# Start-up of a graph attention kernel: weights over two queues, four warm-up transposes fewer, a transpose moved, three loads moved

### Which function is being tuned?

```python
# x [64,128,256], adj [64,128,128], nodemask [64,128], f32; layernorm over the last axis
def att(X, adj, mask, Wqk, Wv):
    q, k = jnp.split(X @ Wqk, 2, axis=-1)
    v = X @ Wv
    agg = jnp.einsum('bij,bjd->bid', adj, k * mask[:, :, None])
    w = 1/16 * mask * jnp.einsum('bid,bid->bi', q, agg)
    return jax.nn.softmax(w, axis=1)[:, :, None] * v
def conv(x, adj, W, b):
    H = (adj != 0).astype(x.dtype)
    w = adj.reshape(N, -1)[:, :C]                  # first row of adj
    Dn = 1 / einsum('nce,ne->nc', H, w)            # 0 where the sum is 0
    Be = 1 / H.sum(axis=1)
    m = Be[:, :, None] * einsum('nce,nch->neh', H, x @ W.T)
    return Dn[:, :, None] * einsum('nce,neh->nch', H, m) + b
x = layernorm(x + att(x, adj, nodemask, Wqk, Wv))
h = layer_norm(relu(conv(x, adj, W1, b1)), gamma, beta)
out = layernorm(x + conv(h, adj, W2, b2) + x)
```

### What was edited?

The second half (key part) of the query and key weights is loaded by SyncE's queue ahead of the first x^T, the first half stays on ScalarE's. The warm-up has 16 transposes in place of 20. The first group's probability transpose stands before the fourth V product in place of after it. The return of the first group's degrees is issued before the second group's adjacency, mask, b2 and x, in place of after them.

```diff
             first = Group(0, 0)
+            sp.dma_start(wqk_raw[:, 1], wqk_t[:, 1]).then_inc(s["wqk_loaded"], 16)
             load_xt(first)
             load_at(first)
             load_am(first)
...
             load_xt(Group(0, 1))
             load_at(Group(0, 1))
+            spread_dn(first)
             load_am(Group(0, 1))
             sp.dma_start(b2_rows[:], b2.partition_broadcast(P)).then_inc(s["b2_loaded"], 16)
             load_x(Group(0, 1))
-            spread_dn(first)
...
-                for i in range(20):
+                for i in range(16):
...
-                pe.wait_ge(s["wqk_loaded"], 16)
+                pe.wait_ge(s["wqk_loaded"], 32)
...
             w_transpose(first)
-            v_product(first, (1, 2, 3), xt_first)
+            v_product(first, (1, 2), xt_first)
             p_transpose(first)
+            v_product(first, (3,), xt_first)
             w2_beta()
...
-            act.dma_start(wqk_raw, wqk_t).then_inc(s["wqk_loaded"], 16)
+            act.dma_start(wqk_raw[:, 0], wqk_t[:, 0]).then_inc(s["wqk_loaded"], 16)
             act.dma_start(wv_raw, wv).then_inc(s["wv_loaded"], 16)
```

### What did one profiled run look like?

One profiled execution on the slowest core, in us unless ns is written; L12 is line 12 of the kernel. 1 busy time (PEld: TensorE's weight loads), 2 busy tenths in 40 slices (PEclk: granted clock), 3 DMA queues, 4 the chain that ended last, 5 costly groups with the idle time before them and its releaser, 6 DMA issues. The chain is left out here.

```text
span 406.5 us, 8049 instructions
## 1 busy us (share of the span) xinstructions
PE 393.7 (97%) x2696; PEld 356.7 (88%) x2696; DVE 335.2 (82%) x1103; ACT 283.5 (70%) x499; POOL 217.0 (53%) x200
## 2 busy tenths in 40 slices
PE   8999999999999999999999999999999999999991
PEld 7888889999898999999899998988999898999770
DVE  2477898897989889798988979897897989887884
ACT  3549575868859496785949688694868859585564
POOL 0834556565555656565565656455565555644132
PEclk9999999999999999999999999999999999999998
DMA  8832406161441616044161613317150441410004
GB/s 258 303 78 34 175 3 207 54 165 49 93 161 54 207 53 194 27 102 147 54 206 55 182 46 100 141 54 206 54 188 20 100 160 54 155 54 27 2 0 156
DMA packets 19633, 44.50 MB, mean 109 GB/s; under 512 B 4356, under 2 KB 4740, under 8 KB 19588
## 3 DMA queue, kind: packets, MB, share of 16 engines
q1 hardware_dynamic: 19016, 42.94, 32.7%
q10 hardware_dynamic: 576, 1.05, 0.7%
HBM read 35.56 MB, written 8.42 MB: 108 GB/s over the span
## 5 line engine op out<-in xcount | busy, mean ns | idle before, releaser
L276 PE MATMUL ps<-w_hi,h_lo 128*128 128x258 f32 x256 | 73.4, 287 | 0.0
L276 PE MATMUL ps<-w_lo,h_hi 128*128 128x256 f32 x256 | 72.5, 283 | 0.0
L276 PE MATMUL ps<-w_hi,h_hi 128*128 128x258 f32 x256 | 72.2, 282 | 0.0
L1024 POOL TENSOR_TENSOR q<-sq 128x512 f32<-128x512 f32 x31 | 43.1, 1389 | 40.5 <-ACT sq L532 40.5
L525 ACT ACTIVATE h<-ps,vec_cols 128x512 f32<-128x512 f32 x64 | 43.8, 684 | 14.5 <-PE ps L276 13.8
L276 PE MATMUL ps<-zt_hi,w_lo 128*128 128x512 f32 x128 | 53.3, 416 | 0.0
L1013 POOL TENSOR_TENSOR u_lo<-u,u_hi 128x512 fp32r<-128x512 f32 x28 | 36.0, 1285 | 28.6 <-ACT u_hi L539 24.9
L276 PE MATMUL ps<-zt_hi,w_hi 128*128 128x512 f32 x128 | 50.5, 394 | 0.0
L276 PE MATMUL ps<-zt_lo,w_hi 128*128 128x512 f32 x128 | 50.3, 393 | 0.0
L555 ACT ACTIVATE x<-r,nmr,rstd 128x256 f32<-128x256 f32 x64 | 33.3, 591 | 23.6 <-DVE nmr L736 23.6
L276 PEld LDWEIGHTS ps<-w_hi,h_lo 128*128 128x128 f32 x256 | 48.6, 190 | 0.0
(11 more groups left out here) (131 smaller groups left out, 1112.6 us busy)
## 6 DMA issues: line engine op xcount, KB each, us to landing
xt_in<-in_xt SPq DMA_DIRECT2D x16, 512.0 KB, 7.7
x_in<-in_x SPq DMA_DIRECT2D x16, 512.0 KB, 7.2
out_x<-y SPq DMA_DIRECT2D x15, 512.0 KB, 2.6
at_in<-in_adj_t SPq DMA_DIRECT2D x16, 256.0 KB, 5.4
a_in<-in_adj SPq DMA_DIRECT2D x16, 256.0 KB, 5.4
mask_in<-in_nodemask SPq DMA_DIRECT2D x16, 256.0 KB, 6.1
dn_rows<-dn_dram SPq DMA_DIRECT2D x16, 256.0 KB, 4.8
f<-in_w_t SPq DMA_DIRECT2D x2, 512.0 KB, 9.4
```

What stands on the lines that cost most here:

```text
L276: mm = nc.tensor.matmul(o if low is None or b == 0 else low, w[a], m[b], start=first and j == 0, stop=last and j == 2)
L1024: Q.tensor_tensor(q1[:, half, :], sq[:, 2 * half, :], sq[:, 2 * half + 1, :], ALU.add).then_inc(s["q1_ready"], 1)
```

### What were the times without the change?

| what | value |
|---|---|
| time, median of 3 | 407.39 us (407.33 to 407.48) |
| profiled execution's own time / its span | 408.26 us / 406.5 us |
| TensorE busy | 393.7 us, 97% of the span |
| VectorE, ScalarE, GpSimd busy | 335.2, 283.5, 217.0 us |
| granted TensorE clock, mean | 0.996 |
| 20 warm-up transposes | from 1.51 us, 4.53 us together |
| TensorE's idle time ahead of `m_product`, ended by the load of its weights | 0.36 us |
| idle ahead of the first `g_product` (for rr), and of the first `w_transpose` (for w_col) | 0.26 and 0.47 us |

### Did it help?

The kernel needs nearly the same time, 0.34% more.

The changed kernel takes 408.57 us (median of 7 runs, 408.37 to 409.21), the kernel before 407.39 us beside it: 1.18 us more, ratio 1.0034, 95% interval 1.0023 to 1.0046. The profiled execution took 409.09 us, with a span of 407.3 us. TensorE is busy 392.0 us (96%), 1.7 us less than before: four transposes are gone, and idle time has come in.

A forecast was written before the change was run, and what follows sets the result against it. The prediction took TensorE, busy 97% of the span, to bound the kernel. It summed 407.4 + 0.5 (late start chain) + 0.3 (moved transpose), less about 0.1, to 408.1 us, range 407.0 to 409.0.

The forecast's parts named there:

- the first mechanism: At the start, 256 KB of weights ahead of x^T land it 0.66 us later; first projection slips about 0.5 us.
- the 0.1 us won back: In the start chain, the second low part of M no longer waits, which returns about 0.1 us.
- the 0.3 us for the moved transpose: Ahead of the last V product, TensorE idles about 0.3 us until the probabilities are ready at 17.88 us.
- the second group's adjacency and mask, though later, should be in by about 21 us: Second group's loads, issued behind the degrees' return, still land by about 21 us; no cost entered in the sum.
- from 24 to 26 us TensorE has no idle time: Where x1 and G are first used, TensorE is never idle, so earlier residuals and degrees' rows buy nothing.

The follow-up runs named there:

- the changed kernel again: The changed kernel with nothing altered, timed once more beside the other follow-up kernels: 408.66 us, ratio 1.0029 to the kernel before.

### Why was the prediction right in its range, and where it was wrong?

The forecast was 408.1 us, 0.7 us more than before, in a range of 407.0 to 409.0; the kernel took 408.57 us, 1.18 us more. The direction was right, and so was the first mechanism, that x^T is late behind the weights. Of the terms of the sum, that one was mis-sized (0.5 us, against 0.63 in TensorE's stream and 0.83 in time), the 0.1 us won back hardly shows, and the 0.3 us for the moved transpose bought no measurable loss, while the late mask, 0.4 us, was put at nothing. That the sum comes close owes something to luck: the transpose's 0.3 us stands about where the mask's 0.4 us belongs.

**Main cause: the first x^T lands later behind 256 KB of weights.** With the split weights and 16 warm-ups alone the kernel took 408.28 us against 407.45, 0.83 us more, which is most of the loss. The prediction put the landing 0.66 us later, from 262 KB at 398 GB/s, and 0.4 us of time after a part is won back. In seven traces with the split weights the rounding of x^T starts at 6.28 us on average, in three without at 5.59: 0.69 us later, about the estimate. The first weight transpose (`w_transpose`, a landmark in TensorE's stream) follows at 16.40 against 15.77 us, so 0.63 us are passed on and hardly anything is won back. M itself was ready earlier, and the first projection still waited 1.45 to 2.31 us for the low part of M, which VectorE makes after that of x^T. The 0.69 us are not shown to be the bytes alone. SyncE now issues the load of x^T at 1.16 us in place of 0.72, because issuing the weights comes first, and from its issue the load took 5.1 us on average in place of 4.8. How much of the lateness is the later issue and how much the bytes ahead was not tested.

The Trainium skill, page "DMA: Bandwidth & Descriptors", section "Issuing engines are not separate DMA queues", says that all issuing engines' transfers run on the same 16 DMA engines and interleave. The traces agree: from 4 to 6 us the changed kernel moved 396 GB/s with its weights issued by two engines, the kernel before 398 with them issued by one.

**The step that failed: "the second group's adjacency and mask, though later, should be in by about 21 us", taken to mean that moving them costs nothing.** The landing was nearly right, 21.1 to 22.7 us in the five traces with all these loads late. What is missing is what waits for them. GpSimd works in program order, and the masking that needs them stands ahead of the first group's rstd, the reciprocal standard deviation of its layer norm. VectorE's bias waits for rstd, and behind the bias stand G's scaling on VectorE, which `z_product` needs, and x1 and then the copy `tt` on ScalarE, which `s_product` needs. With these loads moved alone the kernel took 408.27 us against 407.20, 1.07 us more.

The link is shown from both ends. With the adjacency and mask alone put back in the changed kernel the loss was 0.75 us. With all loads late, but rstd ahead of the masking and the masking held until VectorE's bias is written, it was 0.84 us. Both are the loss of the weights alone. So the late mask adds about 0.4 us (1.18 or 1.21, less about 0.8) in the whole change. The intervals of the ratios overlap there (1.0017 to 1.0040 for the changed kernel again, 1.0010 to 1.0027 with the mask put back); the traces carry the statement: TensorE's stretch between its first two weight transposes is 14.0 us where the mask is in time or where rstd goes ahead and the masking is held, and 14.3 and 15.4 us in the two traces of the changed kernel. In the trace with 15.4 us GpSimd's order alone holds rstd: its input was ready at 22.13 us, but the masking started at 22.75 and took 1.30 us, and rstd started behind it at 24.01. In the trace with 14.3 us and in that of the loads alone, the masking also stretched VectorE's small operation that makes rstd's input (0.84 and 1.12 us in place of 0.17), and both ended within 0.03 us of each other. How the loss divides between the two was not tested.

The two parts add up to less than their sum (0.83 plus 1.07 against about 1.2). The traces suggest why: the masking started at about 21.3 us both with the loads moved alone and in the second trace of the changed kernel, but the late x^T had already moved TensorE's first weight transpose from 15.53 to 16.16 us, so more of the lateness lay hidden. That is read from two traces, and not tested.

**The moved transpose: 0.3 us predicted, none shown.** The idle time ahead of it is real (0.25 to 0.30 us). But rstd, x1 and `tt` come earlier too. In the kernel before `s_product` waited for `tt`, the copy of the second group's projection that ScalarE makes behind x1: `tt` was ready at 26.73 us and `s_product` started at 26.78, 1.95 us after `z_product`. With the transpose moved alone it started 1.78 us after `z_product`, with `tt` ready half a microsecond before, and ran 0.10 us shorter. So of the 0.32 us by which `z_product` moved back, counted from the first weight transpose, 0.28 us came back by the second, and the stretch between the two grew by only 0.04 us. This kernel took 407.36 us against 407.20 (ratio 0.9996 to 1.0014). The step that failed is the reading that from 24 to 26 us TensorE has no idle time, so that an earlier x1 buys nothing: the wait lay just behind that window, at 26.78 us, and the matmul row hides it, since the modelled end of `z_product` covers it.

**What stays open.** With rstd ahead of the masking, but the masking free to run beside VectorE, the kernel took 408.72 us, 1.52 us more than before, though its first 31 us lose less than those of the first trace of the changed kernel (second weight transpose at 30.90 against 31.77 us). Between the second and the last weight transpose the ten traces differ by 0.9 us (329.69 to 330.62 us) with nothing changed there; 330.43 us in this one is part of it. The rest isn't explained. The warm-ups were never varied without the weights.

### What carries over to other kernels?

Here the transfers ran at full rate (396 to 398 GB/s), and loading the weights earlier made the load behind them 0.69 us later: put first what the longest chain needs first, here x^T with its rounding and low part before M's low part can be made. Before a load is moved back, ask what stands behind its consumer in that engine's program order; here the masking wasn't urgent, but the rstd queued behind it was. When a busy row suggests that there is nothing to win, look at the weight-load row as well, and at the waits just behind the window: the 0.18 us wait of `s_product` showed only there. Time a change of under 1 us by its parts, since single traces of one and the same kernel put a transfer 1.5 us apart.

### What was not expected of the hardware?

- A VectorE operation on 4 elements a partition took 0.17 us alone, and 0.84 and 1.12 us when it started beside GpSimd's masking of 1.3 us; the bias operation took 0.16 us alone, 0.36 beside a short GpSimd operation, and 1.25 beside the masking. Each ended with the GpSimd operation.
- The 2 KB store of the degrees goes out on ScalarE's queue. In the kernel before it took 5.6 us to land, while SyncE's loads kept the DMA engines at 380 to 399 GB/s. In the changed kernel, where SyncE holds the later loads back until the store has landed, it took 2.7 us.
- While SyncE waited, the DMA engines ran dry: the changed kernel moved 17 GB/s from 15 to 16 us and 0 from 16 to 17, where the kernel before moved 380 and 395. From 17 to 18 us, with the return of the degrees on its way, they were busy 84% of the time but moved 29 GB/s (300 before). The mask was in 4.0 to 5.6 us after its own issue.
